# A gated cross-mixing block on one core: the kernel's first four tiles reordered, the last feed-forward unit packed, and the last tile's transposes moved

## The chip, the cores and the metric

The kernel runs on one core of a Trainium2 chip. The metric is the device time in microseconds (us) of one execution. The core has five engines that run side by side and wait for one another by semaphores: TensorE (PE, matrix products; its weight loads are shown apart as PEld), VectorE (DVE), ScalarE (ACT), GpSimd (POOL) and SyncE (SP, which here only issues DMAs). PE writes its results to PSUM, a memory of eight banks per partition, which DVE and ACT read and POOL does not here. Everything else lies in SBUF.

## The reference, cut to what matters

`x` and `ctx` are 16 x 128 x 256. With B=16 batches, 128 channels in H=16 groups of 8 heads, L=256:

```python
kv  = v[:, :, :, None, :] * x2[:, :, None, :, :]      # v = layernorm(x), x2 = x1 = ctx
y   = irfft(rfft(kv, n=2*L) * rfft(k, n=2*L))[..., :L] # causal convolution along L with k
y   = y + kv * bias
att = einsum('bhijl,bhil->bhjl', y, x1)
x   = x + tanh(g_xattn) * att
u   = layernorm(x)
g   = silu((u @ gate_w.T) * gate_s) * ((u @ up_w.T) * up_s)   # 704 hidden columns, weights -1, 0 or 1
x   = x + tanh(g_ffn) * (g @ down_w.T) * down_s
```

All data are float32.

## The kernel before, in words

A tile is one of the 16 groups h: 128 rows (8 heads of 16 batches) by 256. The convolution is never done by a transform. For each tile PE forms products `ctx x v` over the heads, `scores(h, w)`, in three waves w of 512 columns in each of four PSUM banks (`g_ps`). DVE multiplies three of the four banks by a Toeplitz matrix of k (`mask_most`, L781, 1536 columns), and ACT copies the fourth to SBUF (`take_quarter`, L548), where POOL multiplies it (`mask_quarter`, L388). The four banks are used by every wave, so that `scores` of the next wave waits for `mask_most` and `take_quarter` of this one. `mix(h, part)` then multiplies the masked scores `A` by the transposed ctx into `out_ps`, and `sum_skip` (L1016) sums the bias term there. `residual1` (DVE, L807) gives `x1`.

The scores take their operands split in two float32r parts (high and low), three stacked copies in `v_stk` and `c_stk`. The high parts are made by ACT (`v_high`, `c_high`), the low parts by POOL (`v_low`, `c_low`), and SP copies each part by DMA into the stacks. Each stack is zeroed once.

The feed-forward part works on pairs of tiles (256 rows): `turn_x(h)` transposes the normalized tile on PE into `turn_ps`, ACT and DVE split it (`xT_high`, `xT_low`), `unit(pair, u)` for u = 0..5 computes gate and up columns in `unit_ps` bank u%2 (12 products, 6 for the last unit, which has 64 rows), ACT takes silu and DVE multiplies (`times_up`, L822), giving `h`. ACT and POOL split `h` (`h_high`, `h_low`), and `down(pair, s, part)` adds three products per unit and half s into `unit_ps` bank s; pair 0 has unsplit products instead (L1057). `residual2` (DVE, L830) adds `x1`, and SP stores. The weights of down are multiplied by their column scales once, by POOL (`scale_down`), and split by ACT and DVE (`down_high`, `down_low`); those of gate and up by ACT and DVE (`gate_up_high`, `gate_up_low`, L841).

The order on every engine is written out by hand. It goes by seconds k = 0..19: in second k, PE does the scores of tile k, the mix of tile k-1, the transposes of tile k-2, in odd k units 0 to 3 of pair k-3 (a), in even k units 4 and 5 and most of down of pair k-4 (b), and in odd k the remainder of down of pair k-5 (r). Seconds 0 to 3 are written out one by one, the others by a loop. On every engine the instructions run in the order written. An instruction that waits holds all behind it.

Of the kernel before, what the change touches and what calls it, by code (L numbers as in the profile page):

```python
# [10 lines left out]
P = 128  # L11
# [20 lines left out]
XSLOTS = 4  # L32
PACK = 4 * L + 4
BIAS = 4 * L
EARLY = 3
LAST = H + 3
# [3 lines left out]
SCAL = 2 + 2 * NU  # L40

# [25 lines left out]
def parts(pair, done):  # L67

    return (pair // 2 - 1) * NU + done


def landed(h):

    return 16 * STACK * (h // DEEP + 1)

# [15 lines left out]
def remainder(k):  # L91

    return k - 5 if k % 2 == 1 and 0 <= k - 5 < H else None

# [6 lines left out]
def flamingo(nc, packed, scalars, gate_up_w, down_w, down_s, out):  # L101
# [8 lines left out]
    with ExitStack() as ctx:  # L110
# [3 lines left out]
        def sem(name):  # L114
# [28 lines left out]
        h_lo = sb("h_lo", [P, NU, TOK], F32R)  # L143
# [32 lines left out]
        half_ready, wide_zeroed, zero_ready, tanh_ready = (  # L176
            sem("half_ready"), [sem(f"wide_zeroed{s}") for s in range(2)], sem("zero_ready"), sem("tanh_ready"))
        wgu_hi_ready, wgu_lo_ready = sem("wgu_hi_ready"), sem("wgu_lo_ready")
        wd_s_ready, wd_scaled, wd_hi_ready, wd_lo_ready = (
            sem("wd_s_ready"), sem("wd_scaled"), sem("wd_hi_ready"), sem("wd_lo_ready"))  # L180
# [10 lines left out]
            sem("g_done"), sem("most_masked"), sem("quarter_out"), sem("quarter_masked"))  # L191
        mix_done, x1_ready = sem("mix_done"), sem("x1_ready")
# [5 lines left out]
        down_done, res_ready = sem("down_done"), sem("res_ready")  # L198
# [25 lines left out]
        def rest_lap(h):  # L224
            return 16 * (h // SLOTS + 1)

# [11 lines left out]
        def _(sp):  # L238
# [16 lines left out]
            def stack_c(h):  # L255
# [6 lines left out]
                for part in range(2):  # L262
                    sp.wait_ge(c_lo_ready if part else c_hi_ready, h + 1)
                    for s in range(STACK):
                        if C_PART[s] == part:
# [3 lines left out]
            def stack_v(h):  # L269
# [6 lines left out]
                for part in range(2):  # L276
                    sp.wait_ge(v_lo_ready if part else v_hi_ready, h + 1)
                    for s in range(STACK):
                        if V_PART[s] == part:
# [3 lines left out]
            def store(pair):  # L283
                for s in range(2):
# [9 lines left out]
            stack_v(0)  # L294
            stack_c(1)
            stack_v(1)
            load_xc(3)
            sp.dma_start(wgu[:, :, :], gate_up_w).then_inc(wgu_loaded, 16)
            stack_c(2)
# [3 lines left out]
            load(4)  # L303
            stack_c(3)
            stack_v(3)
            sp.wait_ge(zero_ready, 1)
            sp.dma_start(wd[:, 0:FULL, :], down_w[0:FULL * P, :].rearrange("(c p) n -> p c n", p=P)
                         ).then_inc(wd_loaded, 16)
            sp.dma_start(wd[P - REST:P, FULL, :], down_w[FULL * P:INTER, :]).then_inc(wd_loaded, 16)
            sp.dma_start(wd_s[:, :], down_s).then_inc(wd_loaded, 16)  # L310
            load(5)

            for k in range(1, LAST + 1):
                if remainder(k) is not None:
                    store(remainder(k))
                if k > 1:
                    stack_c(upcoming(k))
                    stack_v(upcoming(k))
# [5 lines left out]
        def _(pool):  # L324
# [26 lines left out]
            def c_low(h):  # L351
                if not is_tile(h):
                    return
                pool.wait_ge(c_hi_ready, h + 1)
                nc.gpsimd.tensor_tensor(c_sp[:, h % DEEP, 1, :], c_row(h), c_sp[:, h % DEEP, 0, :].bitcast(F32),
# [41 lines left out]
            def scale_down(u):  # L397
                if u == 0:
                    pool.wait_ge(wd_s_ready, 1)
# [755 lines left out]
```

## Time and profile before

| | |
|---|---|
| median of 3 runs | 222.63 us (222.28 to 226.95) |
| the profiled execution | 222.93 us, its span 221.0 us |
| busy: PE, PEld | 201.1 us (91%), 161.9 us (73%) |
| busy: DVE, POOL, ACT | 166.9 us (76%), 163.4 us (74%), 134.3 us (61%) |
| share of the chain that ended last | PE 81%, DVE 13% |
| scores of tile 0, 4 and 6 begin at | 10.91, 50.67 and 75.08 us |

The first masks of tiles 0, 1, 2 and 3 begin on DVE at 11.76, 20.28, 29.13 and 37.25 us, and windows in the rows below are cut there and where scores of a tile begin. The span runs from the first to the last instruction. The profiled execution's time is 1.93 us more than its span, for what lies around it. Busy times count work and not waits. PE's clock was at its upper level over the whole run but for two stretches before 42 us.

### The profile page before, as it was taken

The page shows a single profiled execution, that of the slowest core. Times are in us where ns is not written, and L with a number is a line of the kernel's source. Part 1 is how long each engine was busy: PE and PEld are TensorE (multiplying, and loading weights), DVE is VectorE, ACT ScalarE, POOL GpSimd, SP SyncE. Part 2 cuts the span into 40 slices and gives each one's busy share as a digit, 9 for nine tenths or more (in the row PEclk, how much of TensorE's full clock was granted, in tenths as well). Part 3 has the DMA queues.
Part 4 walks back from the last instruction along what each step waited for, and adds up shares of the span by engine and source line. Part 5 has one row for each costly group of instructions (what it writes and reads, how often), then busy time and mean ns, then how long its engine had stood idle before and what let it go on. Part 6 is the DMA issues. An engine that isn't in the chain of part 4 may idle for free.

```text
span 221.0 us, 6425 instructions
## 1 busy us (share of the span) xinstructions
PE 201.1 (91%) x2438; PEld 161.9 (73%) x2438; DVE 166.9 (76%) x307; ACT 134.3 (61%) x292; POOL 163.4 (74%) x202
## 2 busy tenths in 40 slices
PE   7556776979999999999999999999999999998994
PEld 7433443676968788696969697878878796978983
DVE  6886898899978878878788777977987778734231
ACT  3567565658665875668664967387648644454350
POOL 7786797997967799769986897789796965633240
PEclk9955899799999999999999999999999999999999
DMA  5879839153526051705262243511240101000101
GB/s 135 290 224 351 263 116 342 38 191 98 165 92 199 28 184 57 260 5 169 71 201 86 81 159 112 180 64 59 84 134 8 66 3 49 3 0 3 47 0 47
DMA packets 22213, 25.77 MB, mean 117 GB/s; under 512 B 2664, under 2 KB 18088, under 8 KB 22056
## 3 DMA queue, kind: packets, MB, share of 16 engines
q1 hardware_dynamic: 21616, 24.85, 34.3%
q10 hardware_dynamic: 568, 0.53, 0.7%
q8 instruction: 19, 0.31, 0.6%
q14 instruction: 10, 0.08, 0.1%
HBM read 10.69 MB, written 2.10 MB: 58 GB/s over the span
## 4 chain that ended last, share of the span: by engine, by line
PE 81%; DVE 13%; issue 1%; ACT 1%; DMA 1%; SPq 1%; POOL 0%; DVEq 0%; POOLq 0%
PE out_ps L989 20%; PE unit_ps L945 15%; PE unit_ps L947 13%; PE unit_ps L946 13%; PE g_ps L966 11%; DVE A L781 7%; PE out_ps L1016 4%; PE turn_ps L1002 3%; PE unit_ps L1057 2%; DVE h L822 1%; DMA v_stk<-v_sp 1%; ACT gate L583 1%; DVE wgu_lo L841 1%; DVE of_head L848 1%; SPq L280 1%
## 5 line engine op out<-in xcount | busy, mean ns | idle before, releaser
L781 DVE TENSOR_TENSOR A<-g_ps,ins 128x1536 f32<-128x1536 f32 x48 | 84.3, 1757 | 16.9 <-PE g_ps L966 16.0
L388 POOL TENSOR_TENSOR A<-Gs,ins 128x512 f32<-128x512 f32 x48 | 62.9, 1310 | 17.0 <-ACT Gs L548 16.8
L945 PE MATMUL unit_ps<-xT_hi,wgu_hi 128*128 128x256 f32 x176 | 52.1, 296 | 2.1 <-DVE wgu_lo L841 1.1
L989 PE MATMUL out_ps<-A,cT_wide 128*32 128x128 f32 (+1 forms) x1024 | 50.4, 339 | 0.0
L946 PE MATMUL unit_ps<-xT_lo,wgu_hi 128*128 128x256 f32 x176 | 49.3, 280 | 0.0
L947 PE MATMUL unit_ps<-xT_hi,wgu_lo 128*128 128x256 f32 x176 | 49.3, 280 | 0.0
L394 POOL TENSOR_TENSOR h_lo<-h,h_hi 128x256 fp32r<-128x256 f32 x42 | 30.9, 739 | 23.0 <-ACT h_hi L604 23.0
L548 ACT ACTIVATE Gs<-g_ps 128x512 f32<-128x512 f32 x48 | 28.5, 593 | 21.1 <-PE g_ps L966 20.0
L989 PEld LDWEIGHTS out_ps<-A,cT_wide 128*32 128x32 f32 x1024 | 28.8, 112 | 15.2 <-issue 4.5
L966 PE MATMUL g_ps<-c_stk,v_stk 32*128 32x128 f32 (+1 forms) x512 | 28.8, 322 | 11.8 <-DVE A L781 9.1
L966 PEld LDWEIGHTS g_ps<-c_stk,v_stk 32*128 32x128 f32 x512 | 19.6, 197 | 24.5 <-DVE A L781 11.4
L822 DVE SCALAR_TENSOR_TENSOR h<-unit_ps,scal,gate 128x256 f32<-128x256 f32 (+1 forms) x48 | 23.2, 482 | 18.6 <-ACT gate L583 18.3
L945 PEld LDWEIGHTS unit_ps<-xT_hi,wgu_hi 128*128 128x128 f32 x176 | 33.1, 188 | 4.1 <-DVE wgu_lo L841 1.3
L583 ACT ACTIVATE gate<-unit_ps,scal 128x256 f32<-128x256 f32 (+1 forms) x48 | 22.6, 472 | 19.3 <-PE unit_ps L947 18.6
L946 PEld LDWEIGHTS unit_ps<-xT_lo,wgu_hi 128*128 128x128 f32 x176 | 33.2, 188 | 0.0
L947 PEld LDWEIGHTS unit_ps<-xT_hi,wgu_lo 128*128 128x128 f32 x176 | 33.1, 188 | 0.0
L945 PE MATMUL unit_ps<-wd_hi,h_hi 128*128 128x256 f32 x84 | 24.5, 292 | 1.1 <-DVE h L822 1.1
L947 PE MATMUL unit_ps<-wd_hi,h_lo 128*128 128x256 f32 x84 | 23.7, 282 | 0.0
L946 PE MATMUL unit_ps<-wd_lo,h_hi 128*128 128x256 f32 x84 | 23.7, 282 | 0.0
L604 ACT ACTIVATE h_hi<-h 128x256 fp32r<-128x256 f32 x42 | 17.4, 413 | 9.8 <-DVE h L822 9.7
L362 POOL TENSOR_TENSOR v_sp<-v,v_sp 128x256 fp32r<-128x256 f32 x16 | 12.2, 765 | 7.7 <-ACT v_sp L511 7.7
L945 PEld LDWEIGHTS unit_ps<-wd_hi,h_hi 128*128 128x128 f32 x84 | 15.9, 189 | 2.4 <-DVE h L822 1.7
(70 smaller groups left out, 295.0 us busy)
## 6 DMA issues: line engine op xcount, KB each, us to landing
ins<-packed SPq DMA_DIRECT2D x29, 256.0 KB, 3.6
c_stk<-c_sp SPq DMA_DIRECT2D x48, 128.0 KB, 2.3
v_stk<-v_sp SPq DMA_DIRECT2D x48, 128.0 KB, 2.1
out<-res SPq DMA_DIRECT2D x16, 128.0 KB, 2.8
wgu<-gate_up SPq DMA_DIRECT2D x1, 1408.0 KB, 7.1
wd<-down SPq DMA_DIRECT2D x1, 640.0 KB, 4.8
ins<-packed ACTq DMA_DIRECT2D x2, 256.0 KB, 5.4
ins<-packed SPq DMA_DIRECT2D x2, 128.0 KB, 2.6
```

The source lines that it names most:

```text
L388: nc.gpsimd.tensor_tensor(by_batch(A[:, a_slot(h, w), RG - 1, :], w), by_batch(Gs[:, w, :], w), T(h, w).unsqueeze(1).broadcast_to([P, n, B ...
L394: nc.gpsimd.tensor_tensor(h_lo[:, u, :], h_all[:, u, :], h_hi[:, u, :].bitcast(F32), ALU.subtract).then_inc(h_lo_ready, 1)
L548: nc.scalar.activation(Gs[:, w, :], g_ps[:, RG - 1, :], ACT.Copy).then_inc(quarter_out, 1)
L583: nc.scalar.activation(gate[lo:P, u % 2, :], unit_ps[0:rows, u % 2, 0:TOK], ACT.Silu, scale=scal[0:rows, GS + u:GS + u + 1]).then_inc(silu ...
L604: nc.scalar.activation(h_hi[:, u, :], h_all[:, u, :], ACT.Copy).then_inc(h_hi_ready, 1)
L781: nc.vector.tensor_tensor(by_batch(A[:, a_slot(h, w), 0:RG - 1, :].rearrange("p r n -> p (r n)"), w), by_batch(g_ps[:, 0:RG - 1, :].rearra ...
L822: nc.vector.scalar_tensor_tensor(out=h_all[lo:P, u, :], in0=unit_ps[lo:P, u % 2, at:at + TOK], scalar=scal[lo:P, US + u:US + u + 1], in1=g ...
L945: nc.tensor.matmul(dest, w_hi, a_hi, start=first, stop=False)
L946: nc.tensor.matmul(dest, w_hi, a_lo, start=False, stop=False)
L947: return nc.tensor.matmul(dest, w_lo, a_hi, start=False, stop=last)
L966: last = nc.tensor.matmul(g_ps[:, rg, n * width:(n + 1) * width], v_stk[rows, h % DEEP, bq, m], c_stk[rows, h % DEEP, bq, l], start=True, ...
L989: last = nc.tensor.matmul(out_ps[rg * QUAD:(rg + 1) * QUAD, mb * P:L], w_at, A[:, a_slot(h, w), rg, n * width:(n + 1) * width], start=((mb ...
```

## The change

What it does:

- Start of tile 0: ACT centers the tile and makes the high part of v straight from the centered tile with the scale in one instruction. DVE makes the low part of v the same way, and the low parts of c for tiles 0 to 2 and of v for tile 1. Two of the six stack copies of tile 0 are issued by ACT. POOL and DVE zero the third stack, which ACT did.
- Tiles 0 to 2: each wave's scores come as the outer banks (0 and 3) and the inner banks (1 and 2), and DVE masks bank 0 (512 columns) and banks 1 and 2 (1024 columns) in two instructions. 32 filler products (`keep_warm`) of 128 columns are added between PE's steps of the first four seconds.
- The weights: `scale_down` is gone. The result of down is multiplied by the scales on DVE (`scale_result`), and `residual2` follows later in the second, reading and writing SBUF. `down_low` and one portion of `gate_up_low` go to POOL.
- The last unit (64 rows): the low part of h lies in the free 64 rows of the high part's tile (`rest_low`, DVE), and the weights are loaded twice. Two products take the place of three.
- The end: `turn_x(15)` stands between the two halves of down of pair 12. Down of pairs 12 and 14 goes to the banks of the scores. ACT issues the last store.

The core of the diff:

```diff
 # GpSimd, the start
             inverse_std1(0)
-            c_low(0)
-            v_low(0)
+            nc.gpsimd.memset(c_stk[:, 2, :, :].bitcast(F32), 0.0).then_inc(stk_zeroed[2], 1)
+            nc.gpsimd.memset(cT_wide[:, 1, :, :], 0.0).then_inc(wide_zeroed[1], 1)
             inverse_std1(1)
-            c_low(1)
-            v_low(1)
             inverse_std1(2)
-            c_low(2)
-
             skip_terms(0)
...
 # ScalarE, the start
             c_high(0)
-            v_high(0)
+            act.wait_ge(stk_zeroed[0], 2)
+            act.wait_ge(c_hi_ready, 1)
+            nc.scalar.dma_start(c_stk[STACK - 1::ROWS, 0, :, :].bitcast(F32), c_sp[:, 0, 0, :].bitcast(F32)
+                                ).then_inc(c_stacked[0], 16)
+            center1(0)
+            first_v_high()
+            act.wait_ge(v_hi_ready, 1)
+            nc.scalar.dma_start(v_stk[1::ROWS, 0, :, :].bitcast(F32), v_sp[:, 0, 0, :].bitcast(F32)
+                                ).then_inc(v_stacked[0], 16)
...
+            act.wait_ge(res_ready, H)
+            nc.scalar.dma_start(by_group(out[(H - 1) * P:H * P, :]), res[:, 1, :]).then_inc(res_free[1], 16)
...
 # VectorE
-            def residual2(pair, s):
+            def scale_result(pair, s):
                 dve.wait_ge(down_done, pair + s + 1)
...
-                nc.vector.tensor_tensor(res[:, s, :], unit_ps[:, s, 0:L], x1[:, (pair + s) % XSLOTS, :], ALU.add
+                nc.vector.tensor_tensor(res[:, s, :], down_bank(pair, s), wd_s[:, :], ALU.mult).then_inc(res_scaled, 1)
+
+            def residual2(pair, s):
+                dve.wait_ge(res_scaled, pair + s + 1)
+                nc.vector.tensor_tensor(res[:, s, :], res[:, s, :], x1[:, (pair + s) % XSLOTS, :], ALU.add
                                         ).then_inc(res_ready, 1)
...
+            def rest_low(pair):
+
+                dve.wait_ge(h_hi_ready, units(pair - 2, NU))
+                lo = P - REST
+                nc.vector.tensor_tensor(h_hi[0:REST, FULL, :], h_all[lo:P, FULL, :], h_hi[lo:P, FULL, :].bitcast(F32),
+                                        ALU.subtract).then_inc(rest_low_ready, 1)
...
+                    if has_split_down(b):
+                        rest_low(b)
+                    if k != H:
+                        statistics2(k - 1)
...
 # TensorE
+                if is_fine(h):
+                    if waves(h, w) > 1:
+                        pe.wait_ge(outer_masked, waves(h, w) - 1)
+                    blocks(h, w, (0, RG - 1)).then_inc(outer_done, 1)
+                    keep_warm(between)
+                if waves(h, w) > 1:
                     pe.wait_ge(most_masked, waves(h, w) - 1)
-                    pe.wait_ge(quarter_out, waves(h, w) - 1)
+                blocks(h, w, (1, 2) if is_fine(h) else range(RG)).then_inc(g_done, 1)
...
+                    if has_split_down(pair) and u == FULL:
+                        nc.tensor.matmul(down_bank(pair, s), h_hi[:, u, sl], wd_hi[:, u, :], start=False, stop=False)
+                        last = nc.tensor.matmul(down_bank(pair, s), h_hi[:, u, sl], wd_lo[:, u, :], start=False,
+                                                stop=True)
...
+                    down(b, 0, range(0, FULL - 1))
+                    if k == H:
+                        turn_x(H - 1)
+                    down(b, 1, range(0, FULL - 1))
+                    if b < H - 2:
+                        for s in range(2):
+                            down(b, s, range(FULL - 1, FULL))
```

How instructions stand on an engine, as the built programs list them (number, line, operation, output<-inputs, shape, xcount). First VectorE from the first mask on; `A<-g_ps` is a mask. Before:

```order
24 L781 TENSOR_TENSOR A<-g_ps,ins 128x1536 x2
25 L796 SCALAR_TENSOR_TENSOR skip<-out_ps,tanh_g,ins 128x256
26 L781 TENSOR_TENSOR A<-g_ps,ins 128x1536 x2
27 L745 BN_STATS stats<-ins 128x6
```

Of the change:

```order
24 L846 TENSOR_TENSOR A<-g_ps,ins 128x512
25 L854 TENSOR_TENSOR A<-g_ps,ins 128x1024
26 L846 TENSOR_TENSOR A<-g_ps,ins 128x512
27 L854 TENSOR_TENSOR A<-g_ps,ins 128x1024
28 L881 SCALAR_TENSOR_TENSOR skip<-out_ps,tanh_g,ins 128x256
29 L846 TENSOR_TENSOR A<-g_ps,ins 128x512
30 L854 TENSOR_TENSOR A<-g_ps,ins 128x1024
```

Each mask of tiles 0 to 2 is two instructions. The work between the masks of a tile keeps its place.

Then VectorE in an odd second of the loop (here the first, k = 5), from the last mask's neighbours on. `h<-unit_ps` is `times_up`, `res` is the result. Before:

```order
99 L822 SCALAR_TENSOR_TENSOR h<-unit_ps,scal,gate 128x256
100 L796 SCALAR_TENSOR_TENSOR skip<-out_ps,tanh_g,ins 128x256
101 L745 BN_STATS stats<-ins 128x6
102 L747 BN_AGGR mv<-stats 128x2
103 L751 TENSOR_SCALAR neg_mean<-mv 128x1
104 L752 TENSOR_SCALAR var_eps<-mv 128x1
105 L822 SCALAR_TENSOR_TENSOR h<-unit_ps,scal,gate 128x256
106 L835 TENSOR_TENSOR wd_lo<-wd,wd_hi 128x512
107 L759 BN_STATS stats<-x 128x6
```

Of the change:

```order
109 L907 SCALAR_TENSOR_TENSOR h<-unit_ps,scal,gate 128x256
110 L881 SCALAR_TENSOR_TENSOR skip<-out_ps,tanh_g,ins 128x256
111 L921 TENSOR_TENSOR res<-res,x 128x256 x2
112 L907 SCALAR_TENSOR_TENSOR h<-unit_ps,scal,gate 128x256
113 L799 BN_STATS stats<-ins 128x6
114 L801 BN_AGGR mv<-stats 128x2
115 L805 TENSOR_SCALAR neg_mean<-mv 128x1
116 L806 TENSOR_SCALAR var_eps<-mv 128x1
117 L813 BN_STATS stats<-x 128x6
```

Between the two `times_up` stand the two `residual2` instead of the statistics of the next tile, which come behind the second one.

Last TensorE at the end of second 16, where down of pair 12 gives way to unit 0 of pair 14. Before:

```order
807 L947 MATMUL unit_ps<-wd_hi,h_lo 128x256
808 L1002 MATMUL turn_ps<-ident,xn 128x128 x2
809 L945 MATMUL unit_ps<-xT_hi,wgu_hi 128x256
```

Of the change (18 products of down lie between the last two pieces' ends, of which the first is shown):

```order
785 L1056 MATMUL g_ps<-wd_hi,h_lo 128x256
786 L1119 MATMUL turn_ps<-ident,xn 128x128 x2
787 L1054 MATMUL g_ps<-wd_hi,h_hi 128x256
```

The transposes stood behind all of down and right ahead of the unit that needs them, and now 22 products of down follow them.

## Rows read from the trace of the kernel before

**Rows 1.** The page: busy tenths in 40 slices, granted clock, share of the chain.

```profile
PE   7556776979999999999999999999999999998994
DVE  6886898899978878878788777977987778734231
PEclk9955899799999999999999999999999999999999
PE 81%; DVE 13%; issue 1%; ACT 1%; DMA 1%; SPq 1%; POOL 0%; DVEq 0%; POOLq 0%
```

**Rows 2.** Windows: length, busy PE PEld DVE ACT POOL, PEclk, DMA share, GB/s.

```profile
11.76:20.28 8.52, 3.92 (x38) 2.59 (x42) 5.67 (x4) 5.89 (x11) 6.31 (x7) 0.50 0.84 284
20.28:29.13 8.85, 6.78 (x102) 3.74 (x106) 7.48 (x10) 5.33 (x11) 6.76 (x7) 0.79 0.79 247
37.25:50.67 13.42, 12.17 (x141) 9.31 (x130) 12.16 (x24) 8.31 (x18) 11.70 (x14) 0.87 0.38 126
75.08:86.93 11.85, 11.52 (x150) 9.24 (x149) 10.01 (x17) 8.57 (x20) 11.13 (x14) 1.00 0.34 114
99.31:110.57 11.26, 11.26 (x152) 9.19 (x152) 9.09 (x17) 8.55 (x19) 10.61 (x14) 1.00 0.35 118
```

**Rows 3.** The chain of waits, 6 to 11 us: start, length, what.

```profile
6.45 0.43 ACT v_sp L511
8.16 2.62 DMA v_stk<-v_sp
```

**Rows 4.** Timeline: start, length, engine, line, what [idle before <-releaser]; PE, 0 to 45 us.

```profile
1.56 6.38 PE L1064 MATMUL out_ps<-ident 128*128 128x128 f32 x32 [1.56 <-POOL ident L328]
7.00 0.94 PE L1064 MATMUL out_ps<-ident 128*128 128x128 f32 x7
10.91 0.80 PE L966 MATMUL g_ps<-c_stk,v_stk 32*128 32x256 f32 x8 [2.65 <-DMA v_stk<-v_sp]
```

**Rows 5.** Timeline, DVE, 0 to 45 us: masks and the pieces between them.

```profile
14.43 1.76 DVE L781 TENSOR_TENSOR A<-g_ps,ins 128x1536 f32<-128x1536 f32 x1 [0.91 <-PE g_ps L966]
21.95 0.42 DVE L745 BATCH_NORM_STATS2 stats<-ins 128x6 f32<-128x256 f32 x1
22.83 0.68 DVE L841 TENSOR_TENSOR wgu_lo<-wgu,wgu_hi 128x512 fp32r<-128x512 f32 x1
38.92 0.41 DVE L815 TENSOR_TENSOR xT_lo<-turn_ps,xT_hi 128x256 fp32r<-128x256 f32 x1
```

**Rows 6.** Timeline, DVE and POOL around 62 us.

```profile
62.00 0.68 DVE L835 TENSOR_TENSOR wd_lo<-wd,wd_hi 128x512 fp32r<-128x512 f32 x1
62.03 1.24 POOL L362 TENSOR_TENSOR v_sp<-v,v_sp 128x256 fp32r<-128x256 f32 x1 [1.13 <-ACT v_sp L511]
```

**Rows 7.** Timeline, 157 to 184 us: an odd second, DVE, POOL and PE.

```profile
166.87 0.42 DVE L745 BATCH_NORM_STATS2 stats<-ins 128x6 f32<-128x256 f32 x1
167.74 0.48 DVE L822 SCALAR_TENSOR_TENSOR h<-unit_ps,scal,gate 128x256 f32<-128x256 f32 x1
167.09 0.74 POOL L394 TENSOR_TENSOR h_lo<-h,h_hi 128x256 fp32r<-128x256 f32 x1 [1.14 <-ACT h_hi L604]
168.27 0.39 PE L945 MATMUL unit_ps<-xT_hi,wgu_hi 128*128 128x256 f32 x1
```

**Rows 8.** Timeline, PE, 196 to 221 us.

```profile
203.35 0.38 PE L1002 MATMUL turn_ps<-ident,xn 128*128 128x128 f32 x2
204.66 0.39 PE L945 MATMUL unit_ps<-xT_hi,wgu_hi 128*128 128x256 f32 x1 [0.93 <-DVE xT_lo L815]
213.06 0.39 PE L945 MATMUL unit_ps<-wd_hi,h_hi 128*128 128x256 f32 x1 [0.38 <-DVE h L822]
217.38 0.28 PE L947 MATMUL unit_ps<-wd_hi,h_lo 128*128 128x256 f32 x1
```

**Rows 9.** The chain's last piece, then SP's last two stores in the timeline.

```profile
217.70 0.42 DVE res L830
...
217.80 1.19 SPq L287 DMA_DIRECT2D out<-res  x2
```

More of the change, by code:

```diff
@@ L225, in rest_lap, with down_bank @@
             return 16 * (h // SLOTS + 1)
+        def down_bank(pair, s):
+            return g_ps[:, (pair - (H - 4)) + s, 0:L] if in_score_banks(pair) else unit_ps[:, s, 0:L]
         def by_group(rows):
@@ L283, in store @@
             def store(pair):
-                for s in range(2):
+                for s in range(2 if pair < H - 2 else 1):
                     row = (pair + s) * P
@@ L947, in split_product, with scores @@
                 return nc.tensor.matmul(dest, w_lo, a_hi, start=False, stop=last)
-            def scores(h, w):
+            def scores(h, w, between=0):
                 if not is_tile(h):
@@ L967, in scores, with mix @@
                                                 c_stk[rows, h % DEEP, bq, l], start=True, stop=True)
-                last.then_inc(g_done, 1)
-            def mix(h, part):
+                return last
+            def mix(h, first, last):
                 if not is_tile(h):
                     return
-                if part == 0:
+                if first == 0:
                     pe.wait_ge(cT_ready, h + 1)
@@ L983, in mix @@
                         pe.wait_ge(x1_ready, h)
-                blocks = [(0, 2), (0, 3), (0, 0)] if part == 0 else [(0, 1)] + [(1, bq) for bq in range(BQ)]
-                for mb, bq in blocks:
+                for mb, bq in MIX[first:last]:
                     w, n, width = (bq // 2, bq % 2, L) if mb == 0 else (2, bq, P)
@@ L1071, in _ @@
                              ).then_inc(bias_spread, 1)
-            for k in range(LAST + 1):
+            keep_warm(6)
+            scores(0, 0)
+            keep_warm(2)
+            scores(0, 1, 3)
+            sum_skip(0)
+            scores(0, 2, 3)
+            keep_warm(2)
+            scores(1, 0, 2)
+            sum_skip(1)
+            mix(0, 0, 2)
+            scores(1, 1)
+            mix(0, 2, 8)
+            scores(1, 2)
+            keep_warm(2)
+            scores(2, 0)
+            sum_skip(2)
+            mix(1, 0, 3)
+            scores(2, 1)
+            mix(1, 3, 8)
+            scores(2, 2)
+            turn_x(0)
+            keep_warm(12)
+            scores(3, 0)
+            sum_skip(3)
+            mix(2, 0, 3)
+            turn_x(1)
+            scores(3, 1)
+            mix(2, 3, 8)
+            unit(0, 0)
+            scores(3, 2)
+            unit(0, 1)
+            unit(0, 2)
+            unit(0, 3)
+            for k in range(EARLY + 1, LAST + 1):
                 a, b, r = first_half(k), second_half(k), remainder(k)
                 scores(k, 0)
-                if r is not None:
+                if r is not None and r < H - 2:
                     for s in range(2):
                         down(r, s, range(FULL, NU))
+                elif r is not None:
+                    for s in range(2):
+                        down(r, s, range(FULL - 1, NU))
                 if b is not None:
                     sum_skip(k)
-                mix(k - 1, 0)
-                if b is None and k > 3:
+                mix(k - 1, 0, 3)
+                if b is None and k != H + 1:
                     turn_x(k - 2)
                 scores(k, 1)
-                if k == 3:
-                    turn_x(k - 2)
-                mix(k - 1, 1)
+                mix(k - 1, 3, 8)
                 if b is None:
```

384 lines of the change are left out of this document (227 added, 157 removed).

## The prediction, made before the changed kernel was run

> **What bounds the kernel now.** I read the page's slices first [rows 1]: PE is busy for nine tenths or more from the ninth slice (about 50 us) to the last, and the chain that ended last is 81% PE. So from 50 us on, only fewer products or fewer PE waits shorten the run. Before that PE is half idle and DVE busy. Then I read the windows [rows 2]. In the second of tile 0 (11.76 to 20.28 us) PE works 3.92 us and DVE 5.67 of 8.52, PE at its lower clock level (granted 0.50, which is 1.2 GHz). In the next, DVE works 7.48 of 8.85. In the last stretch ahead of tile 4 (37.25 to 50.67) DVE works 12.16 and PE 12.17 of 13.42. So the first seconds are a chain of DVE masks with short gaps: 1.76 us of mask, then scores, then a mask again, and the gap between is 0.91 us in the worst row kind [rows 5]. Third, the start: v's high part on ACT at 6.45, its stack copy from 8.16 landing after 2.62 us, and the first scores at 10.91 [rows 3, 4]. Last, the end [rows 8, 9]: two PE waits (0.93 us for tile 15's transposed low part, 0.38 for a bank), last product 217.66, last result 218.12, last store issued by 218.99 and landed some 2 us later.
>
> **Start.** ACT made v's high part at 6.45 to 6.87 after DVE's normalization. Now ACT centers (0.5) after its own stack issue (to about 5.15) and scales and splits in one go (0.5): high part at 6.15. DVE's low part (0.5) comes at 6.75, SP's last copy is issued from 6.85, and with the same 2.62 us it lands at 9.45. The six fillers behind the bias product: 16 fillers before took 6.38 us as 32 instructions [rows 4], 0.20 each, and the seven from 7.00 on took 0.13 each. Twelve instructions from 8.3 end at 9.8 to 10.7. I take scores at 9.8, first mask at 10.2 against 11.76: **1.55 us** (bounds 0.6 to 1.8).
>
> **Tiles 0 to 3.** The mask of 1536 columns takes 1.76, DVE's read of 256 PSUM columns 0.41 [rows 5], so 1.05 ns per column and 0.14 fixed: 0.68 and 1.22 us for the two pieces. Instructions overlap by some 0.09 us, so a wave costs 1.72 in place of 1.67; I take 1.75 (upper bound 1.90, without overlap). What it buys: while DVE masks the inner banks, PE writes the outer ones of the next wave, so DVE need not stop. I therefore add up DVE's own work, from start to start. Small parts are 0.4 us each, statistics 0.85 (21.95 to 22.83 in [rows 5]), a gate-up low part 0.7 to 1.0.
> - Tile 0: 3 x 1.75 + skip 0.4 = 5.65: tile 1's mask at 15.9 (before 20.28).
> - Tile 1: 5.25 + statistics 0.85 + residual 0.4 + skip 0.4 + memset 0.3 = 7.2: tile 2 at 23.1 (29.13).
> - Tile 2: 5.25 + 2 x 0.85 + residual, skip and transposed low part 1.2 + gate-up low part 0.9 = 9.05: tile 3 at 32.2 (37.25).
> - Tile 3 to the second unit's product of gate and up: 3 x 1.67 + statistics 0.85 + two gate-up low parts 1.8 + five small parts 2.1 = 9.75: 41.95. I add 0.9 for waits that DVE will have (mix of tile 1 is late for its residual, POOL's work beside the low parts): 42.85. Unit 3 needs this and takes 12 x 0.118 = 1.4 us: scores of tile 4 at 44.3, against 50.67.
>
> So tile 4 starts **6.4 us** earlier, the 1.55 in it. Below it I hold 3 us (half of the DVE gaps stay, because something else than the banks ends them), above it 7.5 (no waits). The cover for it: PE has time between masks (3.92 of 8.52 busy), fillers included, as long as they run at 0.13 us; the twelve before tile 3 (3 us) stand in a wait for a mask of some 4 us. POOL loses five low parts (0.74 each) and six scalings, gains three weight parts, which it finishes under PE's down.
>
> **Second 6.** The window 75.08 to 86.93 has 11.85 us, and its like from 99.31 has 11.26 [rows 2]. The difference is DVE's `down_low(2)` ahead of unit 4's product. It moves to POOL in second 5: **0.6 us** (0 to 0.6).
>
> **Last unit.** Six products of 0.12 us become four in each of seven pairs. Five of these lie in the PE-bound part: 5 x 0.24 = **1.2 us**. The others are in the end. `rest_low` (0.4, DVE) comes behind the last mask, about 0.8 us before PE needs it, with the stacked weights loaded early: no cost.
>
> **The scaled result.** Two scalings take the place of the two residuals at the same spot, so PE's bank comes free as before. The two residuals (0.75 in a row) stand where the statistics stood (0.87, 166.87 to 167.74 [rows 7]), and the next tile's statistics come 1.1 us later; ACT's centering then holds the silu of unit 2 by as much, and DVE's mask after it by 0.2, for which PE waits at most 0.1. But there is no slack: unit 3 starts at 168.27, as soon as the product that begins at 167.74 is through. In [rows 6] a DVE subtraction of two SBUF operands begins at 62.00 and POOL's at 62.03 takes 1.24 us instead of 0.74: it waits for the other. The residual of before read PSUM and SBUF, and that of now reads SBUF twice, while POOL's low part begins at 167.09 [rows 7]. If DVE's second residual waits for POOL's 0.74, the product ends 0.65 later and PE waits as long. Bounds per odd second 0 and 0.65, in six seconds; no row shows two such DVE instructions in a row against POOL's, and I take 0.3: **1.8 us lost** (0 to 3.9).
> The Trainium skill, page "SBUF — State Buffer", section "Who interferes with whom", says that a VectorE instruction with two SBUF inputs contends with a GpSimd instruction that reads SBUF, the one that issued first holds the shared pair for the whole instruction, and the other fully blocks. By that rule the loss would be 3.9 us and not 1.8. The trace agrees on the waiting itself (1.24 for 0.74), and is silent on who wins twice in a row.
>
> **The end**, in times of before. Down of pair 12 needs no bank: it starts at 198.4 and not 198.9. Its first twelve products end at 199.8, the transposes then wait for tile 15, whose statistics, root and normalization moved up (ready about 200.1): 0.4 us lost. Then 0.2 for them and 22 products: unit 0 at 203.1 against 204.66: 1.5. At pair 14 down waits no more for the bank but for POOL's low part of unit 3, so only 0.1 of the 0.38 goes; two products fewer give 0.24. Then two scalings and two residuals stand where two residuals stood: last result about 1.2 us behind the last product, not 0.46, less what the parallel store issue on ACT saves: 0.5 lost. Sum **1.35 us** (0.5 to 1.9).
>
> **Sum** against the profiled execution: 222.93 - 6.4 - 0.6 - 1.2 + 1.8 - 1.35 = 215.2 us. Its own time is 0.3 above the median of 222.63, so 214.9 by that; I say **214.9 us**, 3.5% less. The 2% that a measurement of this kernel tells from no change end at 218.2.
>
> **Rivals.**
> 1. *The port takes all.* As worked out above, 3.9 for 1.8: 217.0 us. For it: 1.24 against 0.74. Against: both residuals may be through before POOL gets in, POOL's part comes 0.22 us after the first. This is what the page's rule makes of it. Chance 0.2.
> 2. *The lead-in does not close up*: the change does not do what it says, because the gaps are ended by something else: POOL's quarter masks, ACT (three more instructions per tile ahead of the quarter's copy), or stack copies that land late while the DMA share is 0.84 [rows 2]. Gain 3.0 in place of 6.4: 218.3, on the edge of no change. For it: POOL is busy 6.31 of 8.52. Against: it is less busy after the change. Chance 0.14.
> 3. *The fillers cost, and it is slower than before.* If PE's clock stays at the lower level as in 11.76 to 20.28, the 64 added filler instructions take 0.20 us each, 12.8 us; if they all stood on the path the time would be 214.9 + 12.8 = 227.7, slower by 2.3%. It decides from about 39 of the 64 on, where 0.20 each eats the 7.75 gained. For it: PEclk 0.50 in that window. Against: the clock fell behind an idle PE, which the fillers fill, and most fillers stand in waits. Chance 0.03.
> 4. *Better than forecast*: no port cost and no added waits: 214.9 - 1.8 - 1.1 = 212.0. Chance 0.1.
>
> **How the numbers follow.** The forecast has the remaining 0.53. Its own bounds and the rivals 1, 2 and 4 give 211.5 to 218.6, which leaves out the third and the far side of the second and fourth. Faster by over 2% (below 218.2): 0.53 + 0.1 + 0.17 of the first + 0.06 of the second = 0.86. Slower: 0.02 of the third. Same: 0.12.
>
> **What would show it.** First mask near 10.2 us; masks of tiles 1, 2, 3 near 15.9, 23.1, 32.2; DVE without gaps over 0.3 us in tiles 0 to 2; granted clock 1.00 from 10 to 30 us; scores of tile 4 at 44.3. An even second of 11.26 and an odd one of 12.04 plus the port's part, seen as a PE wait on DVE's `h` and as DVE or POOL rows drawn out beside each other. At the end unit 0 of pair 14 without the 0.93 us wait. Wrong it would be if masks wait for PE at the old rate, if POOL's quarter mask releases `mix`, or if odd seconds grow beyond 12.7.

## The result, and the profile after

| | before | after |
|---|---|---|
| median | 222.77 us (222.28 to 226.95) | 220.25 us (219.66 to 220.43) |
| the profiled execution, its span | 222.93 us, 221.0 us | 219.66 us, 217.9 us |
| chain that ended last | PE 81%, DVE 13% | PE 45%, POOL 20%, DVE 14% |
| scores of tile 4, 6 and 15 begin at | 50.67, 75.08, 181.14 us | 44.49, 69.56, 178.89 us |
| from there to the end of the span | 39.8 us | 39.0 us |

The ratio is 0.989, 95% interval 0.987 to 0.991: 2.5 us gained where 7.7 were forecast, which is no change by the bound of 2%. Some executions of the kernels below have a mean granted clock of 0.94 to 0.99 and take 1 to 8 us longer, so I compare kernels by the lengths of their seconds behind tile 4 too.

The page of the changed kernel, the slices and the chain, to be held against [rows 1]:

```profile
PE   7999899999999999999999999999999999999993
DVE  7888999999778888987988888987888778943432
PEclk9999999999999999999999999999999999999999
PE 45%; POOL 20%; DVE 14%; issue 8%; ACT 8%; DMA 2%; SPq 1%; ACTq 0%; DVEq 0%; POOLq 0%
```

The hole of the first eight slices is closed. But the chain that ended last no longer runs through PE for most of the way: less than half of it is PE now. Its windows, cut at the first masks of tiles 0, 1 and 2, then from tile 3's mask to the scores of tile 4, and then an even second (6), an odd and an even one (7 and 8), with the columns of [rows 2]:

```profile
10.15:16.65 6.50, 6.28 (x51) 4.87 (x52) 5.78 (x8) 5.45 (x11) 6.49 (x7) 1.00 0.85 280
16.65:24.60 7.95, 7.27 (x111) 4.85 (x110) 7.31 (x15) 5.64 (x12) 6.06 (x8) 1.00 1.02 349
33.55:44.49 10.94, 10.94 (x141) 8.80 (x141) 10.52 (x23) 8.89 (x19) 8.17 (x9) 1.00 0.15 47
69.56:81.29 11.73, 11.55 (x149) 9.28 (x148) 9.79 (x18) 9.10 (x23) 10.39 (x13) 1.00 0.44 143
81.29:93.97 12.68, 12.21 (x154) 9.70 (x154) 11.05 (x24) 6.52 (x16) 8.46 (x10) 1.00 0.30 99
93.97:105.69 11.72, 11.55 (x149) 9.27 (x148) 9.78 (x17) 9.07 (x23) 10.41 (x13) 1.00 0.44 144
```

In the first second the clock is 1.00 where it was 0.50, and the second is 6.50 us long instead of 8.52. An even second takes 11.72 where before it took 11.26 [rows 2], an odd one 12.68 where before it took 12.28. So the lead of 6.2 us at tile 4 is down to 2.3 us at tile 15. The forecast had it unchanged there: 0.6 and 1.2 us more against 1.8 of loss.

The end of an odd second (7) of the changed kernel and the start of the even one behind it, in the timeline (start, length, engine, line, what, idle before and its releaser); DVE first, then POOL, ACT and PE:

```profile
89.80 0.48 DVE L907 SCALAR_TENSOR_TENSOR h<-unit_ps,scal,gate 128x256 f32<-128x256 f32 x1 [0.34 <-ACT gate L623]
90.60 1.29 DVE L921 TENSOR_TENSOR res<-res,x 128x256 f32<-128x256 f32 x2
91.81 0.47 DVE L907 SCALAR_TENSOR_TENSOR h<-unit_ps,scal,gate 128x256 f32<-128x256 f32 x1
92.21 0.41 DVE L799 BATCH_NORM_STATS2 stats<-ins 128x6 f32<-128x256 f32 x1
...
90.82 0.79 POOL L421 TENSOR_TENSOR h_lo<-h,h_hi 128x256 fp32r<-128x256 f32 x1 [1.14 <-ACT h_hi L641]
...
93.19 0.51 ACT L525 ACTIVATE v<-ins,neg_mean 128x256 f32<-128x256 f32 x1 [2.01 <-DVE var_eps L806]
93.91 0.45 ACT L623 ACTIVATE gate<-unit_ps,scal 128x256 f32<-128x256 f32 x1
95.47 0.59 ACT L588 ACTIVATE Gs<-g_ps 128x512 f32<-128x512 f32 x1
...
92.34 0.39 PE L1054 MATMUL unit_ps<-xT_hi,wgu_hi 128*128 128x256 f32 x1 [0.27 <-DVE h L907]
96.70 0.51 PE L1084 MATMUL g_ps<-c_stk,v_stk 32*128 32x256 f32 x8 [0.16 <-DVE A L866]
```

Two things are to be seen. The two residuals (L921) take 1.29 us together and begin 0.22 us before POOL's low part; the product `h` behind them comes at 91.81, and PE waits for it. And the statistics of the next tile begin at 92.21, behind the residuals and the product. ACT stood idle for 2.01 us until they came. Its centering at 93.19 stands ahead of the silu of units 2 and 3 (93.91, 95.12) and of the quarter's copy, which comes at 95.47, 1.5 us after the scores began at 93.97.

### The profile page after: what moved, and what is told of

The parts are those of the page before. It is cut to its first block, busy times and chain, and to the rows that moved or that the text cites. A ratio compares the mean times of both kernels' runs of the same rounds, so it can differ in the third digit from the quotient of the medians.

```text
span 217.9 us, 6575 instructions
## 1 busy us (share of the span) xinstructions
PE 206.9 (95%) x2488; PEld 167.7 (77%) x2488; DVE 175.3 (80%) x336; ACT 131.9 (61%) x296; POOL 155.7 (71%) x190
## 4 chain that ended last, share of the span: by engine, by line
PE 45%; POOL 20%; DVE 14%; issue 8%; ACT 8%; DMA 2%; SPq 1%; ACTq 0%; DVEq 0%; POOLq 0%
PE out_ps L1106 11%; PE g_ps L1084 7%; POOL A L415 7%; POOL h_lo L421 6%; PE unit_ps L1054 6%; PE unit_ps L1056 5%; PE unit_ps L1055 5%; DVE res L921 3%; PE out_ps L1133 3%; PE unit_ps L1191 3%; ACT gate L623 2%; DVE A L854 2%; POOL rstd L371 2%; DVE skip L881 2%; DVE h L907 2%
## 5 line engine op out<-in xcount | busy, mean ns | idle before, releaser
L866 DVE TENSOR_TENSOR A<-g_ps,ins 128x1536 f32<-128x1536 f32 x39 | 68.5, 1755 | 8.3 <-PE g_ps L1084 7.6
L415 POOL TENSOR_TENSOR A<-Gs,ins 128x512 f32<-128x512 f32 x48 | 61.7, 1285 | 8.2 <-ACT Gs L588 8.1
L1106 PE MATMUL out_ps<-A,cT_wide 128*32 128x128 f32 (+1 forms) x1024 | 48.0, 329 | 0.0
L421 POOL TENSOR_TENSOR h_lo<-h,h_hi 128x256 fp32r<-128x256 f32 x35 | 26.1, 747 | 19.1 <-ACT h_hi L641 19.0
L907 DVE SCALAR_TENSOR_TENSOR h<-unit_ps,scal,gate 128x256 f32<-128x256 f32 (+1 forms) x48 | 23.1, 481 | 17.6 <-ACT gate L623 17.5
L641 ACT ACTIVATE h_hi<-h 128x256 fp32r<-128x256 f32 (+1 forms) x42 | 17.3, 411 | 7.7 <-DVE h L907 7.6
L364 POOL TENSOR_TENSOR rstd<-var_eps,minus_half 128x1 f32<-128x1 f32 x16 | 9.5, 592 | 11.7 <-DVE var_eps L806 11.7
L389 POOL TENSOR_TENSOR v_sp<-v,v_sp 128x256 fp32r<-128x256 f32 x14 | 10.3, 736 | 9.4 <-ACT v_sp L544 9.4
L1199 PE MATMUL unit_ps<-ident 128*128 128x128 f32 x96 | 15.1, 315 | 1.6 <-POOL ident L351 1.6
L1199 PEld LDWEIGHTS unit_ps<-ident 128*128 128x128 f32 x96 | 13.5, 222 | 2.2 <-POOL ident L351 1.6
L525 ACT ACTIVATE v<-ins,neg_mean 128x256 f32<-128x256 f32 x16 | 8.1, 506 | 11.1 <-DVE var_eps L806 11.0
```

The lines of the kernel that those rows point to most:

```text
L415: nc.gpsimd.tensor_tensor(by_batch(A[:, a_slot(h, w), RG - 1, :], w), by_batch(Gs[:, w, :], w), T(h, w).unsqueeze(1).broadcast_to([P, n, B ...
L421: nc.gpsimd.tensor_tensor(h_lo[:, u, :], h_all[:, u, :], h_hi[:, u, :].bitcast(F32), ALU.subtract).then_inc(h_lo_ready, 1)
L866: nc.vector.tensor_tensor(by_batch(A[:, a_slot(h, w), 0:RG - 1, :].rearrange("p r n -> p (r n)"), w), by_batch(g_ps[:, 0:RG - 1, :].rearra ...
L907: nc.vector.scalar_tensor_tensor(out=h_all[lo:P, u, :], in0=unit_ps[lo:P, u % 2, at:at + TOK], scalar=scal[lo:P, US + u:US + u + 1], in1=g ...
L1106: done = nc.tensor.matmul(out_ps[rg * QUAD:(rg + 1) * QUAD, mb * P:L], w_at, A[:, a_slot(h, w), rg, n * width:(n + 1) * width], start=((mb ...
L1199: nc.tensor.matmul(unit_ps[:, 1, 0:P], ident[:, :], ident[:, :], start=True, stop=True)
```

## The experiments

Each kernel is one edit of the changed kernel. Times are medians of all executions of a kernel.

**e1: the residuals behind the statistics.**

```diff
-                    if r is not None:
-                        residual2(r, 0)
-                        residual2(r, 1)
+                    statistics1(upcoming(k))
                     if a is not None:
                         times_up(a, 1)
-                    statistics1(upcoming(k))
                     statistics2(k - 1)
+                    if r is not None:
+                        residual2(r, 0)
+                        residual2(r, 1)
```

> The two additions of x1 (residual2) stand behind the statistics in an odd second, and the statistics of the next tile are back between skip and the second times_up. Theory A (the place: in the changed kernel these two hold the second product of gate and up and the statistics behind it, and so unit 3 and ACT's centering): odd seconds fall from 12.68 us to about 12.3, even ones from 11.72 by 0.1 to 0.2, together 0.5 to 0.6 per pair and 3 to 3.5 us of 220.25: 217. Theory B (POOL and DVE wait for each other on SBUF wherever the additions stand): the additions still take 1.3 us for the two and the gain stays under 1 us.

Measured: 215.21 us (213.78 to 220.36; 214.56 without the longest, whose mean clock was 0.969), ratio 0.959, interval 0.952 to 0.967. The scores of tiles 4 and 15 begin at 44.28 and 173.57. Its windows of an odd and an even second, and DVE in the odd one:

```profile
80.25:92.31 12.06, 12.06 (x153) 9.68 (x152) 10.81 (x24) 7.40 (x17) 9.09 (x11) 1.00 0.25 78
92.31:103.58 11.27, 11.27 (x150) 9.19 (x150) 9.67 (x17) 8.55 (x20) 9.84 (x13) 1.00 0.53 176
```

```profile
89.31 0.42 DVE L799 BATCH_NORM_STATS2 stats<-ins 128x6 f32<-128x256 f32 x1
90.18 0.47 DVE L907 SCALAR_TENSOR_TENSOR h<-unit_ps,scal,gate 128x256 f32<-128x256 f32 x1
91.45 1.10 DVE L921 TENSOR_TENSOR res<-res,x 128x256 f32<-128x256 f32 x2
```

The chain that ended last is 90% PE again. PE is busy for the whole of both windows, and from 62 to 180 us no PE wait is left in the view of waits. The residuals still take 1.10 us for two, beside POOL's other low part at 91.19, and cost nothing there. Theory A holds, and the gain is larger than expected, since the even seconds return to 11.26 as well. By the profiled executions the order costs the changed kernel 219.66 - 213.78 = 5.9 us. Of it 0.2 lie before tile 4, 5.1 between the scores of tiles 4 and 15, and 0.6 behind these.

**e2: `rest_low` behind the second statistics**, in the even second:

```diff
-                    if has_split_down(b):
-                        rest_low(b)
                     if k != H:
                         statistics2(k - 1)
+                    if has_split_down(b):
+                        rest_low(b)
```

> The low part of the last unit (rest_low) stands behind the statistics of x1 in an even second, not ahead of them. Theory C (its 0.42 us ahead of the statistics passes through ACT's centering, normalization and bias product to the copy of the quarter, for which the scores' second wave waits): the 0.27 us PE wait in odd seconds goes, six times, 1.6 us: 218.6. If instead PE needs rest_low itself by then, a wait of up to 0.2 us comes ahead of the last products of down, and the gain is 0.5 us or less.

Measured: 220.47 us, seconds of 11.72 and 12.69 as in the changed kernel. This part of the change loses nothing; theory C falls.

**e3: both.**

> Both moves together. If A and C are separate waits they add up to about 4.5 to 5 us: 215.5. If they sit on one chain (DVE's queue into the next second), less than the larger one plus 0.5 us: 216.5 to 217.

Measured: 217.29 us, 2.7 more than the three executions of e1 near clock 1.00, and above what was expected either way. Even seconds 11.26, odd ones 12.60, which is 0.53 more than in e1. In this order the remainder of down finds `rest_low` (L928) late. The timeline of POOL, DVE and PE in an odd second of e3:

```profile
81.62 0.73 POOL L389 TENSOR_TENSOR v_sp<-v,v_sp 128x256 fp32r<-128x256 f32 x1 [1.13 <-ACT v_sp L544]
81.93 0.70 DVE L928 TENSOR_TENSOR h_hi<-h,h_hi 64x256 fp32r<-64x256 f32 x1
82.73 0.36 PE L1184 MATMUL unit_ps<-wd_hi,h_hi 128*128 128x256 f32 x1 [0.52 <-issue]
```

`rest_low` takes 0.70 us beside POOL's low part of v, for 0.42 in e1 and e2, and PE goes on 0.1 us after its end. (The profile names no releaser for this wait. The kernel has PE wait for `rest_low` there.) So the place ahead of the statistics, where the change has it, is right as long as nothing else delays them.

**e4: the addition with one operand** (the residual is left out of the output):

```diff
-                nc.vector.tensor_tensor(res[:, s, :], res[:, s, :], x1[:, (pair + s) % XSLOTS, :], ALU.add
+                nc.vector.bn_stats(spare[:, s, :], res[:, s, :]
```

> The addition of x1 is left out and its place in the order is held by a statistics instruction that reads res alone (one SBUF operand, about 0.4 us as the addition is by itself), so the output lacks the residual. Theory B (the pair on SBUF): the two take 0.85 us and not 1.29, the second product of gate and up comes 0.45 earlier, odd seconds fall by 0.4 to 0.5 and the time by about 2.5 us, to 217.7. Theory A without the pair: nothing changes in the time.

Measured: 216.64 us, seconds of 11.72 and 12.14. DVE in its odd second:

```profile
90.34 0.74 DVE L922 BATCH_NORM_STATS2 spare<-res 128x6 f32<-128x256 f32 x2
91.00 0.47 DVE L908 SCALAR_TENSOR_TENSOR h<-unit_ps,scal,gate 128x256 f32<-128x256 f32 x1
```

Two such instructions take 0.74 us, as two additions do where POOL is not beside them (0.75 at the end of the changed kernel). Without the second SBUF operand the odd second is 0.54 shorter, which is 1.29 less 0.75. The even second stays at 11.72: the statistics (91.38) begin 1.8 us ahead of the next scores (93.15), exactly as in the changed kernel (92.21 and 93.97). In e1 that distance is 3.0 us (89.31 and 92.31). So there were two losses: the extra wait beside POOL in the odd seconds, and the place of the statistics in the even ones. Between the scores of tiles 4 and 15 the changed kernel takes 134.4 us, e4 131.7 and e1 129.3: 2.7 us for the wait beside POOL and 2.4 for the place.

**g1: e1 with the addition of one operand** (the residual is left out again).

> The kernel with the residuals behind the statistics (e1), and in place of the two additions of the residual the same vector engine reads res alone (the residual is left out of the output). Base: 215.2 us median, 213.8 its fastest. Theory A (the place decides): behind the statistics nobody waits for the pair, so that its 1.10 us against 0.75 costs nothing there: within 0.4 us of the base, odd seconds 12.07 us as there. Theory B: the contention costs wherever it stands, POOL's low part of unit 3 being held by the additions: 1 to 2 us faster than the base, odd seconds below 11.9.

Measured: 214.44 us; e1, run again on the same chip, 214.37. Odd seconds 12.06 to 12.09. Behind the statistics the wait beside POOL costs nothing: theory A.

**f3: only the first statistics ahead**, to tell the two losses apart from the other side:

```diff
+                    statistics1(upcoming(k))
                     if r is not None:
                         residual2(r, 0)
                         residual2(r, 1)
                     if a is not None:
                         times_up(a, 1)
-                    statistics1(upcoming(k))
                     statistics2(k - 1)
```

> The changed kernel with the next tile's first statistics moved ahead of the two residuals in each odd second, and the other statistics left behind them. The changed kernel takes 220.25 us median. Theory A (two separate losses): the even second's 0.46 us comes from ACT's centering, which needs these statistics and stands ahead of the second unit's silu; with them on time the even seconds go back to 11.26 us, while the odd second keeps its late scaled product and PE loses 0.8 to 1.0 us there, as h comes 0.45 later still: odd seconds 12.9 to 13.1, even 11.3, total 219.5 to 220.5. Theory B (one loss, all of it POOL's late low part of unit 3, which sees only the sum of what stands ahead of it): even seconds stay at 11.7 and odd ones grow by 0.45: 222.5 to 223.

Measured: 218.96 us (217.68, at a granted clock of 1.00, to 223.81). All even seconds are 11.26, odd ones 12.73 to 12.76 but the first. That is theory A, with the odd seconds 0.2 shorter than it said. The even second hangs on the statistics of the next tile, which ACT's centering needs, and not on the sum of what stands ahead of POOL's low part of unit 3. In the odd second `h` comes late. The residuals take 0.75 us there, as they do alone, so an odd second can lose 0.7 us with no wait beside POOL at all. DVE and PE in the timeline of an odd second:

```profile
92.98 0.75 DVE L921 TENSOR_TENSOR res<-res,x 128x256 f32<-128x256 f32 x2
93.65 0.48 DVE L907 SCALAR_TENSOR_TENSOR h<-unit_ps,scal,gate 128x256 f32<-128x256 f32 x1
94.18 0.38 PE L1054 MATMUL unit_ps<-xT_hi,wgu_hi 128*128 128x256 f32 x1 [0.56 <-DVE h L907]
```

How the late statistics reach PE can be read by setting even second 8 of the changed kernel (from 93.97) beside that of e1 (from 92.31). POOL and PE of the changed kernel, then ACT, POOL and PE of e1:

```profile
101.08 0.75 POOL L421 TENSOR_TENSOR h_lo<-h,h_hi 128x256 fp32r<-128x256 f32 x1
101.93 0.36 PE L1054 MATMUL unit_ps<-wd_hi,h_hi 128*128 128x256 f32 x1
...
92.88 0.60 ACT L588 ACTIVATE Gs<-g_ps 128x512 f32<-128x512 f32 x1
98.39 0.74 POOL L421 TENSOR_TENSOR h_lo<-h,h_hi 128x256 fp32r<-128x256 f32 x1
99.89 0.28 PE L1054 MATMUL unit_ps<-wd_hi,h_hi 128*128 128x256 f32 x1
```

PE loses the 0.46 us in two places, about half in each. The silu of unit 2 is late, DVE's mask behind it too, and the second wave's scores begin 2.73 us into the second for 2.50. And ACT's copy of the quarter comes 1.50 us into the second for 0.57, so that POOL's queue is 1.0 us late: its low part of unit 3 ends at 101.83, and down begins 0.1 us behind it, where in e1 it had been ready for 0.76 us. (For so short a wait the profile names no releaser. The kernel has PE wait for that low part there.)

**f1: e1 without the added fillers** (products of the identity that only keep PE busy: six behind the bias product, those between waves and halves, and twelve ahead of tile 3, 32 in all).

> The kernel with the residuals behind the statistics (e1), now without the fillers behind the bias product, between the waves and between the two halves of the fine scores of tiles 0 to 2. Base: 215.2 us median, 213.8 its fastest. Theory A: the fillers keep TensorE's clock at 1.00, which costs little, since they stand in waits for masks; without them the clock falls to 0.5 in tiles 0 to 2, and the scores, which now stand between two masks, take twice as long: first scores of tile 4 2 to 4 us later, total 217 to 219. Theory B: the clock stays up without them; then DVE's inner masks no longer wait behind fillers (0.26, 0.47 and 0.33 us in the trace of the changed kernel): 0.5 to 1.1 us faster, 214.2.

Measured: 219.67 us (217.65 to 221.94; the kept trace is of the longest). First PE's timeline of e1 for a part of `mix`, then of this kernel the clock's slices from the page, the same part of `mix`, and the scores of tile 3:

```profile
24.94 1.50 PE L1106 MATMUL out_ps<-A,cT_wide 128*32 128x256 f32 x24
```

```profile
PEclk9855858599999999999999999999999999999999
28.71 2.79 PE L1106 MATMUL out_ps<-A,cT_wide 128*32 128x256 f32 x24
38.61 0.80 PE L1084 MATMUL g_ps<-c_stk,v_stk 32*128 32x256 f32 x8 [3.25 <-DVE A L854]
```

The clock is at its lower level (0.5, which is 1.2 GHz) in four of the first eight slices and below 0.9 in three more, `mix` takes 2.79 us for 1.50, PE stands idle for 3.25 us ahead of tile 3, and the scores of tile 4 start at 52.46 instead of 44.28. Runs at a mean clock of 0.953 to 0.968 took 217.65 to 220.1. Against e1's 214.4 and 213.8 on the other chips the fillers are worth 3 to 6 us; I expected 2 to 4. Theory A holds: the trace of e1, which differs by the fillers alone, has 0.998. The Trainium skill, page "TensorE: Matmul & The Clock Gate", Part 1, says that the array's clock follows how busy PE has been; these two traces agree.

**f2: e1 with coarse masks and unsplit scores in tiles 0 to 2**; the fillers between the halves go with them.

> The kernel with the residuals behind the statistics (e1), with one mask for each wave of tiles 0 to 2 instead of two pieces, and the scores of those tiles in one piece. Base: 215.2 us median. Theory A (the step of the prediction on tiles 0 to 3): the two pieces let PE write the next wave's outer banks while DVE masks the inner ones, and without them DVE stops 0.5 to 0.9 us for each of eight waves, so that scores of tile 4 start 3.5 to 5.5 us later: total 219 to 220.5. Theory B: the gain of the lead-in comes from the earlier start and from the low parts taken off DVE and POOL; then it is lost by at most 1 us: 216.

Measured: 217.23 us, scores of tile 4 at 47.06: 2.8 us later than in e1 (2.0 later than in its second run), and 3.6 earlier than in the kernel before. It lies between the theories. PE and DVE wait for each other in turn again, and two of the clock's slices are at 0.5. PE in tiles 0 and 2, and the slices:

```profile
PEclk9955999999999999999999999999999999999999
12.02 0.80 PE L1075 MATMUL g_ps<-c_stk,v_stk 32*128 32x256 f32 x8 [1.31 <-DVE A L866]
...
26.72 0.51 PE L1075 MATMUL g_ps<-c_stk,v_stk 32*128 32x256 f32 x8 [1.31 <-DVE A L866]
```

So the masks in two pieces, with the fillers between them, carry two to three of the 6.4 us. Some of that may come through the clock; no run tells the two apart.

**f4: e1 with fewer fillers between the halves, and the last residual early.**

> The kernel with the residuals behind the statistics (e1), with one filler in place of two or three between the two halves of the fine scores, and the last pair's first residual right behind its scaling. Base: 215.2 us median, 213.8 its fastest. Theory A: DVE's inner masks wait 0.2 to 0.4 us less behind fillers in four places, the clock stays at 1.00, and the last store is issued 0.4 us earlier: 1.0 to 1.3 us faster in all, 212.6 at its fastest. Theory B: the masks end their waits by the scores themselves and the last store waits for the second half's result all the same: within 0.3 us of the base.

Measured: 218.21 us (214.63 to 219.09), where e1 took 215.21 (213.78 to 220.36): not faster. Up to 21 us it leads by 0.7 us, and then the stack of tile 2 has not landed. PE in its timeline, and below it the same place in e1:

```profile
24.52 0.51 PE L1087 MATMUL g_ps<-c_stk,v_stk 32*128 32x256 f32 x8 [2.52 <-DMA v_stk<-v_sp]
```

```profile
22.94 0.50 PE L1084 MATMUL g_ps<-c_stk,v_stk 32*128 32x256 f32 x4 [0.23 <-DMA v_stk<-v_sp]
```

In e1 the stack lands just in time, so a shorter DVE chain meets it. That is at most 0.9 us of the 2.52: the stack itself landed 1.6 us later than in e1, although SP began to issue its copies earlier (16.26 against 16.85 us). The DMA engines are at a share of 1.02 in the window from 16.65 us of the changed kernel above; why the landing moved, no run shows. Two of f4's runs are at a clock of 0.967, without a trace that tells where it fell. The early residual gave nothing either. The last store is issued 1.43 us after the last product's start; in e1 it is 1.44.

**g2: e1 with both last stores issued by SP.**

> The kernel with the residuals behind the statistics (e1), with the last half's store issued by SP behind the other, as in the kernel before. Base: 215.2 us median, 213.8 its fastest; there SP's issue runs from 209.00 for 0.54 us and ACT's from 209.34 for 0.60. Theory A: SP's second issue follows its first at 209.54 and so starts 0.2 us later than ACT's: 0.1 to 0.3 us slower. Theory B: the two issues side by side hinder each other, and nothing is gained by ACT: 0 to 0.2 faster.

Measured: 215.69 us; from the scores of tile 15 to the end 38.7, against 38.4 in e1 on the same chip. SP's two issues take 1.19 us together, as in [rows 9]. ACT's store is worth 0.2 to 0.3 us: theory A. The medians of g2 and g3 are 1.3 us above e1's 214.37 on that chip, but in their traces 1.2 and 1.4 us of it lie ahead of the scores of tile 4 (46.33 and 46.53 against 45.10), where the kernels are the same.

**g3: e1 with tile 15's transposes in their old place**, right ahead of the last pair's units.

> The kernel with the residuals behind the statistics (e1), with TensorE's transposes of tile 15 moved back behind the last two pieces of down, directly ahead of the last pair's units; statistics, root and normalization stay where the change put them. Base: 215.2 us median, of it 38.33 us from the scores of tile 15 to the end of the span. Theory A (the prediction's step on the end): unit 0 waits again for the high and low part of the transposed tile, about 0.9 us, and the 0.41 us that TensorE waits ahead of the transposes in the base goes: 0.4 to 0.6 us slower, 38.8. Theory B: the gain of the end is that of the stacked unit and of the bank alone; then within 0.1 us.

Measured: 215.71 us; from the scores of tile 15 to the end 38.9, against 38.4: 0.5 us, theory A. PE in g3, then in e1:

```profile
198.24 0.38 PE L1054 MATMUL unit_ps<-xT_hi,wgu_hi 128*128 128x256 f32 x1 [0.93 <-DVE xT_lo L900]
```

```profile
192.57 0.44 PE L1119 MATMUL turn_ps<-ident,xn 128*128 128x128 f32 x2 [0.41 <-ACT xn L604]
203.87 0.36 PE L1054 MATMUL g_ps<-wd_hi,h_hi 128*128 128x256 f32 x1 [0.47 <-POOL h_lo L421]
```

The wait of 0.93 is that of [rows 8]. The new place trades it for 0.41. The wait of 0.47 for POOL ahead of the last down stands in g3 as well.

**g0: e1 again**, on another chip.

> The kernel with the residuals behind the statistics (e1) once more, in five rounds beside the three others, to set its time against the kernel before on another chip: 214 to 215.5 us, ratio 0.957 to 0.967, where its runs have a granted clock near 1.00. If the lead-in's clock falls in some runs, these are 1 to 6 us longer.

Measured: 214.37 us (214.24 to 214.81), ratio 0.960, interval 0.957 to 0.963. That is 4% under the kernel before; the longest of its six runs is 4.8 us under the shortest of the changed kernel.

## Why the prediction was wrong, by its own steps

- **Start, held.** First mask at 10.15 us, forecast 10.2.
- **Tiles 0 to 3, held in the sum, partly by luck.** Masks of tiles 1, 2 and 3 begin at 16.65, 24.60 and 33.55; forecast were 15.9, 23.1 and 32.2, so each is late by 0.75 to 1.5. Waits of the inner masks, behind fillers (0.26, 0.47, 0.33), are 1.1 us of it. What follows tile 3's mask made it good: 10.94 us instead of the 12.1 I had from 32.2 to 44.3. There the 0.9 us that I had added for DVE's waits did not come, and two low parts took 1.45 us and not 1.8. Scores of tile 4 at 44.49, forecast 44.3. The gain was 6.2 of 6.4.
- **Second 4, not in the sum.** It grew from 11.98 to 12.29, in e1 too. DVE's 768-column low part takes 1.92 us beside POOL, for 1.39 before. That this is the reason, no run shows. The row:

```profile
47.11 1.92 DVE L936 TENSOR_TENSOR wgu_lo<-wgu,wgu_hi 128x768 fp32r<-128x768 f32 x1
```

- **Second 6, held.** With the statistics in time (e1) it is 11.26, 0.59 less than before.
- **Last unit, held.** Odd seconds of e1 are 12.07 against 12.28: 0.21 per pair; forecast 0.24.
- **The scaled result: the step that failed.** The term was mis-sized: 1.8 us (0 to 3.9) forecast, 5.7 measured (5.9 between the changed kernel and e1, less the 0.2 ahead of tile 4). It had two parts. The wait beside POOL was put at 0.3 per odd second and measured at 0.54 (e4), about 3 us in all; the bound of 0.65 held it. The sign of being wrong that I had set, odd seconds beyond 12.7, did not show it: they are 12.68, but for the first. The other part was written off: "ACT's centering then holds the silu of unit 2 by as much, and DVE's mask after it by 0.2, for which PE waits at most 0.1". It measured 0.46 us per even second (f3 against the changed kernel). DVE's mask is 0.26 late, near what I had, but PE waits 0.23 for it, and loses as much again where down waits for POOL's low part of unit 3, a path that the prediction does not have. What I missed is the queue of ACT: its idle of 2.01 us ended by the statistics is no slack, since two silus, the high part of v and the quarter's copy are queued behind that centering, and POOL's work behind the copy. My bound for it was a guess and stood in no row.
- The Trainium skill, page "SBUF — State Buffer", section "Who interferes with whom", says that a DVE instruction with two SBUF inputs contends with a GpSimd instruction that reads SBUF, and that whichever issued first holds the shared pair for its whole instruction. The trace agrees: the first residual was ahead of POOL's low part, POOL ran then (0.79), and the second residual waited for it, 0.54 us. The 3.9 us that the prediction worked out by that rule are the loss beside POOL alone, which measured about 3; the statistics are not in them.
- **The end.** 1.35 forecast (0.5 to 1.9). From the scores of tile 15 on, 1.5 were gained in e1 and 0.9 in the changed kernel, where the order costs 0.6 more; of either, 0.2 belong to the last unit in the odd second 15. The wait of 0.93 went, 0.43 came at the transposes, and POOL's low part holds the last down for 0.44, where 0.38 was the bank's wait before and 0.28 were forecast. The last result is ready 1.1 us behind the last product (forecast 1.2).
- **The rivals.** The first had one of the two losses: it put 3.9 us where 5.7 were lost, and had 217.0 us where 220.25 were measured. The second (the lead-in does not close up) is refuted by the scores of tile 4 at 44.49, the third (fillers cost) by f1. Without the failed term, the sum is 222.93 - 6.4 - 0.6 - 1.2 - 1.35 = 213.4 us; e1's profiled execution took 213.78, and g0's 214.57.

## What to carry to other kernels

When work is inserted ahead of a short instruction that another engine waits for, look at what is queued behind the waiting instruction on that engine, and price the whole queue, not the one instruction. An idle stretch that ends with "released by X" is slack only up to the point where X's consumer is next needed. Where an addition can go anywhere in a stage, put it behind the work that others wait for: here the same two additions cost 5.9 us in one place, about half of it without any wait beside POOL (e4), and nothing 1.9 us later.

## What the runs showed of the hardware

- Two DVE additions with both operands in SBUF, in a row, take 0.75 us alone, 1.29 with a POOL low part beginning 0.22 us after the first, and 1.10 with one beginning 0.26 us before the first. A 64-row subtraction of 256 columns takes 0.42 alone and 0.70 behind POOL's low part (e3). Of a 768-column one on DVE and POOL's mask of 512 columns, which has 1.29, the one that began later was drawn out: DVE's 1.92 in the changed kernel, where the mask began 0.18 us ahead of it, and in the kernel before POOL's 2.00, where the mask began 0.54 us behind DVE's 1.39.
- The granted clock differs between executions of one kernel: e1 took 213.78 at 0.998 and 220.36 at 0.969. g3 has the same lead-in as e1; its trace has two slices at 0.8 between 21 and 32 us, and that of e1 none. The kernel before had 0.94 to 0.97 in every one of its runs beside these.
- The lead-in now stands near the limit of its DMAs. Its window from 16.65 us moves 349 GB/s at a share of 1.02, where before the like window moved 247 at 0.79, and PE waits there for the landing of tile 2's stack (0.26 us in the changed kernel, 2.52 in f4, where it landed 1.6 us later than in e1).
